# The norm between the mixer and the feed-forward part: one operation per tile for the integers, column arithmetic by pairs and halves, another order of the tensor work

### What does this kernel compute?

```python
def activation_quant(x):
    s = 127.0 / jnp.max(jnp.abs(x), axis=-1, keepdims=True)
    return jnp.clip(jnp.round(s * x), -128, 127) / s

def ternary_matmul(x, w):
    return jnp.matmul(x, jnp.sign(w).T)

# feed-forward; rms_norm(x) is (x - mean) / sqrt(var + 1e-8)
xq = activation_quant(rms_norm(x))
g = silu(ternary_matmul(xq, W_g)); u = ternary_matmul(xq, W_u)
return ternary_matmul(g * u, W_d)

# the model
x = layernorm(x + mixer(x))        # mixer ends in y @ out_proj_w.T, y: tokens x 4096
x = layernorm(x + ffn(x))          # tokens x 2048, hidden width 8192
```

### Which lines change?

- The scaled value is shifted by 1536 and written by one ScalarE operation per tile (128 x 2048) as f16; the eviction after the transposes takes the shift off again. VectorE's rounding operations and the two small buffers are gone; all 8 tiles have an integer buffer of their own, laid over regions that are free at that time.
- VectorE's column arithmetic is done for two tiles at once, ScalarE's roots and GpSimd's columns for four.
- Step sizes are spread by one f32 matmul of 512 columns per half of the tokens, in place of one of 128 columns per tile.
- The last projection pass runs one unit over all tiles and three tile by tile; the transposes stand between the tiles, from tile 3 on. Two of the second-round evictions move to VectorE.
- Two units instead of four are plain products; the scheme of seven products begins with the third.
- The raw residual is stored as soon as a tile's sum is made. GpSimd no longer norms it; in the first chunk's down passes VectorE does it on each loaded piece, ahead of the addition.
- The weight ring has five slots from the start; it had four in the projection.

The core of the diff (`tt` a token tile, `h` a half of the tokens, `m` gate or up columns of a unit):

```diff
+    LO = 2
+    Q0 = 1536.0
...
-    v_t = [at(196608 + j * 2048, 512, F32) for j in range(2)]
-    q_t = [at(200704, HID, F16), at(208128, HID, F16)]
+    q_t = [at((139264, 143360, 155648, 159744, 0, 4096, 8192, 12288)[tt], HID, F16) for tt in range(NTT)]
...
     def slot_of(n):
-        return n % 4 if n < 16 else (n - 16) % 5
+        return n % 5
 
     def before_in_slot(n):
-        if n < 4 or n == 20:
-            return None
-        return n - 4 if n < 20 else n - 5
+        return n - 5 if n >= 5 else None
...
-            dst = pb[tt][:, :].bitcast(F16)
+            dst = pb[max(tt - rnd, 0)][:, :].bitcast(F16)
             for k in range(8):
-                mm = te.transpose(dst[:, k * 128:(k + 1) * 128], q_t[tt % 2][:, (rnd * 8 + k) * 128:(rnd * 8 + k + 1) * 128],
-                                  ident16)
+                mm = te.transpose(dst[:, k * 128:(k + 1) * 128], q_t[tt][:, (rnd * 8 + k) * 128:(rnd * 8 + k + 1) * 128], ident16)
             mm.then_inc(qT_mm.mark(tt, rnd), 1)
 
-        def step_rows(tt):
+        def step_rows(h):
             t.wait_ge(f_const_v, 0)
-            t.wait_ge(nrm_v, tt, "diag")
-            t.wait_ge(qT_ev, tt, 1)
-            te.matmul(pb[tt][:, 0:128], ones32, diag32, start=True, stop=True).then_inc(step_mm.mark(tt), 1)
...
-            for u in range(4 if pn < 3 else 2):
+            for u in range(4 if pn < 3 else 1):
                 if pn or u >= 2:
                     project(te, t, pn, u, range(NTT))
-        t.wait_ge(unit_in[slot_of(14)], 14)
-        t.wait_ge(unit_in[slot_of(15)], 15)
+        for n in (13, 14, 15):
+            t.wait_ge(unit_in[slot_of(n)], n)
         for tt in range(NTT):
-            for n in (14, 15):
+            for n in (13, 14, 15):
                 for k in range(8):
                     mm = te.matmul(pb[tt][:, :], y_tile((n - 12) * 8 + k, tt), wop_r[slot_of(n)][:, k, :],
                                    start=False, stop=(n == 15 and k == 7))
             mm.then_inc(op_mm.mark(3, tt), 1)
-            if tt >= 3:
-                transposes((tt - 3) // 2, (tt - 3) % 2)
-        transposes(3, 0)
-        transposes(2, 1)
-        transposes(3, 1)
-        for tt in range(4):
-            step_rows(tt)
-        for q in range(4):
-            transposes(4 + q, 0)
-            standard(q)
-            transposes(4 + q, 1)
-            if q:
-                step_rows(3 + q)
-        step_rows(7)
-        for q in range(4, 8):
-            standard(q)
+            if tt == 3:
+                transposes(0, 0)
+            elif tt == 4:
+                transposes(0, 1)
+                transposes(1, 0)
+            elif tt == 5:
+                transposes(1, 1)
+                transposes(2, 0)
+            elif tt == 6:
+                transposes(2, 1)
+                transposes(3, 0)
+                transposes(3, 1)
+        step_rows(0)
+        standard(0, 0, 0)
+        transposes(4, 0)
+        transposes(4, 1)
+        standard(0, 0, 1)
+        transposes(5, 0)
+        transposes(5, 1)
+        standard(1, 0, 0)
+        transposes(6, 0)
+        transposes(6, 1)
+        transposes(7, 0)
+        transposes(7, 1)
+        standard(1, 0, 1)
+        step_rows(1)
+        for i in range(2):
+            for m in range(2):
+                standard(i, 1, m)
         for c in range(2):
-            lo = 4 if c == 0 else 0
+            lo = LO if c == 0 else 0
...
+            v.wait_ge(nrm_v, a, "amax")
+            ve.reciprocal(col("qs", a, 2), col("amax", a, 2)).then_inc(nrm_v.mark(a, "ramax"), 1)
+            v.wait_ge(nrm_v, a, "ramax")
+            ve.tensor_scalar(col("qs", a, 2), col("qs", a, 2), 127.0, None, ALU.mult).then_inc(nrm_v.mark(a, "qs"), 1)
+            v.wait_ge(nrm_v, a, "qs")
+            ve.tensor_mul(col("qb", a, 2), col("mean", a, 2), col("qs", a, 2)).then_inc(nrm_v.mark(a, "mq"), 1)
+            v.wait_ge(nrm_v, a, "mq")
+            ve.tensor_scalar(col("qb", a, 2), col("qb", a, 2), -1.0, Q0, ALU.mult, ALU.add).then_inc(nrm_v.mark(a, "qb"), 1)
+
+        def transposed(tt):
+            v.wait_ge(qT_mm, tt, 1)
+            ve.tensor_scalar(xq_r[1][tt // 4][:, :, (tt % 4) * 128:(tt % 4 + 1) * 128],
+                             pb[tt - 1][:, :].bitcast(F16).rearrange("p (k c) -> p k c", k=8), Q0, None,
+                             ALU.subtract).then_inc(qT_ev_v.mark(tt, 1), 1)
...
-            v.wait_ge(nrm_g, tt, "step")
-            if tt:
-                v.wait_ge(step_mm, tt - 1)
-            ve.tensor_scalar(diag32, ident32, col("step", tt), None, ALU.mult).then_inc(nrm_v.mark(tt, "diag"), 1)
-            v.wait_ge(step_mm, tt)
+            v.wait_ge(nrm_g, h, "step")
+            if h:
+                v.wait_ge(step_mm, 0)
+            ve.tensor_mul(diag32.rearrange("p (t c) -> p t c", t=4), ident32.unsqueeze(1).to_broadcast([128, 4, 128]),
+                          col("step", 4 * h, 4).unsqueeze(2).to_broadcast([128, 4, 128])).then_inc(nrm_v.mark(h, "diag"), 1)
+
+        def step_copy(h):
+            v.wait_ge(step_mm, h)
             v.wait_ge(op_mm, 3, NTT - 1)
-            ve.tensor_copy(step_row[:, tt * 128:(tt + 1) * 128], pb[tt][:, 0:128]).then_inc(step_ev.mark(tt), 1)
+            ve.tensor_copy(step_row[:, h * 512:(h + 1) * 512], pb[4 if h else 2][:, :]).then_inc(step_ev.mark(h), 1)
...
+            aggregate(tt)
+            if tt % 2:
+                norm_columns(tt - 1)
+            if tt == 6:
+                step_diag(0)
...
+        step_copy(0)
+        standard_post(0, 0, 0)
+        standard_post(0, 0, 1)
+        standard_post(1, 0, 0)
+        step_diag(1)
+        transposed(6)
+        transposed(7)
+        standard_post(1, 0, 1)
+        step_copy(1)
+        v.wait_ge(qT_ev, NTT - 1, 0)
...
+                    v.wait_ge(nrm_g, tt // 4, "kd")
                     if c == 0:
                         v.wait_ge(acc_in[n % 6], n)
                         dst = acc_t[n % 6]
+                        ve.tensor_scalar(dst, dst, col("rstd", tt), col("mr", tt), ALU.mult,
+                                         ALU.subtract).then_inc(dn_r.mark(pn, tt), 1)
+                        v.wait_ge(dn_r, pn, tt)
                     else:
                         v.wait_ge(r2_in[pn], 0)
                         dst = r2_t[tt][:, pn * 512:(pn + 1) * 512]
-                    v.wait_ge(nrm_g, tt, "kd")
+                    v.wait_ge(dn_mm, c, pn, tt)
                     ve.scalar_tensor_tensor(dst, bank_of(c, tt)[:, :], col("kd", tt), dst, ALU.mult,
                                             ALU.add).then_inc(dn_ev.mark(c, pn, tt), 1)
...
         def transposed(tt, rnd):
+            s.wait_ge(f_const_v, "q0")
             s.wait_ge(qT_mm, tt, rnd)
-            se.copy(xq_r[rnd][tt // 4][:, :, (tt % 4) * 128:(tt % 4 + 1) * 128],
-                    pb[tt][:, :].bitcast(F16).rearrange("p (k c) -> p k c", k=8)).then_inc(qT_ev.mark(tt, rnd), 1)
+            if tt == 4:
+                s.wait_ge(qT_mm, 2 * rnd + 1, 1)
+            se.activation(xq_r[rnd][tt // 4][:, :, (tt % 4) * 128:(tt % 4 + 1) * 128],
+                          pb[max(tt - rnd, 0)][:, :].bitcast(F16).rearrange("p (k c) -> p k c", k=8), AF.Identity,
+                          bias=minus_q0).then_inc(qT_ev.mark(tt, rnd), 1)
+
+        def quantize(tt):
+            s.wait_ge(nrm_v, tt - tt % 2, "qb")
+            if tt < 4:
+                mixer_done(s)
+            else:
+                s.wait_ge(unit_free, 12)
+            se.activation(q_t[tt], r_t[tt], AF.Identity, bias=col("qb", tt), scale=col("qs", tt)).then_inc(nrm_s.mark(tt, "q"), 1)
...
-        for tt in range(NTT):
-            s.wait_ge(nrm_v, tt, "qb")
-            for j in range(4):
-                if tt or j >= 2:
-                    s.wait_ge(nrm_v, *((tt, "q", j - 2) if j >= 2 else (tt - 1, "q", j + 2)))
-                se.activation(v_t[j % 2], r_t[tt][:, j * 512:(j + 1) * 512], AF.Identity, bias=col("qb", tt),
-                              scale=col("qs", tt)).then_inc(nrm_s.mark(tt, "v", j), 1)
-            norm_roots(tt)
-            if 2 <= tt < 5:
-                transposed(tt - 2, 0)
-                transposed(tt - 2, 1)
-            if tt == 5:
-                transposed(3, 0)
-                transposed(3, 1)
...
+        sign_unit(GU0)
+        sign_unit(GU0 + 1)
+        quantize(0)
+        quantize(1)
+        transposed(0, 0)
+        transposed(0, 1)
+        transposed(1, 0)
+        quantize(2)
+        quantize(3)
+        transposed(1, 1)
+        transposed(2, 0)
+        norm_roots(0)
+        transposed(2, 1)
+        transposed(3, 0)
+        transposed(3, 1)
+        quantize(4)
+        quantize(5)
+        transposed(4, 0)
+        transposed(4, 1)
+        quantize(6)
+        quantize(7)
+        norm_roots(1)
+        for m in range(2):
+            gate_silu(0, 0, m, 0, (s1_t, v2_t)[m][0])
         transposed(5, 0)
+        transposed(5, 1)
+        transposed(6, 0)
+        transposed(7, 0)
```

(136 more changed lines are left out.)

143 lines of the change are left out of this document (43 added, 100 removed).

### Where does the old version spend its time?

How to read it: one execution, slowest core, us unless ns; L and a number is a source line. 1 busy time by engine, 2 the same in 40 slices (tenths; PEclk the granted TensorE clock), 3 DMA queues, 4 the chain that set the end, 5 groups by cost and what they waited for, 6 DMA issues and landing times.

```text
span 2513.7 us, 37578 instructions; the slowest of 8 cores (2496.5 to 2513.7 us)
## 1 busy us (share of the span) xinstructions
PE 2347.9 (93%) x12880; PEld 1143.2 (45%) x12880; DVE 1422.9 (57%) x2258; ACT 1054.3 (42%) x1048; POOL 105.6 (4%) x189
## 2 busy tenths in 40 slices
PE   4698999999999999997379999999998999999998
PEld 1355555555555554443234444444443444444443
DVE  0677878787887882434427677720115777662223
ACT  0465666666666660003433444442213444443220
POOL 1000000000000000001100000000000000000000
PEclk8899999999999999998689999999999999999999
DMA  9443343424343338533154455456774554448533
GB/s 148 71 93 76 88 102 79 111 76 113 78 105 85 96 94 176 127 68 101 67 100 86 86 90 93 85 105 134 144 162 93 90 92 86 84 86 188 113 67 134
DMA packets 62264, 256.08 MB, mean 102 GB/s; under 512 B 7040, under 2 KB 15680, under 8 KB 40448
## 3 DMA queue, kind: packets, MB, share of 16 engines
q0 software_dynamic: 29712, 160.80, 36.8%
q1 hardware_dynamic: 32368, 92.87, 11.3%
HBM read 388.95 MB, written 25.49 MB: 165 GB/s over the span
## 4 chain that ended last, share of the span: by engine, by line
PE 85%; DMA 7%; DVE 3%; ACT 2%; issue 2%; DVEq 0%; SPq 0%; POOL 0%; ACTq 0%; another core or an unknown queue 0%; POOLq 0%
PE pb L316 25%; PE pb L500 25%; PE pb L555 12%; PE pb L454 4%; PE pw L555 4%; PE pw L500 4%; PE pb L494 2%; PE pw L362 2%; DMA space<-x_q 2%; DMA space<-x_tok 2%; PE pw L454 1%; PE pw L346 1%; DMA space<-a_dram 1%; DMA acc_dram<-space 1%; PE pb L333 1%
## 5 line engine op out<-in xcount | busy, mean ns | idle before, releaser
L316 PE MATMUL pb<-space 128*128 128x512 bf16 (+1 forms) x3184 | 710.1, 380 | 3.5 <-DMA space<-wip 3.5
L500 PE MATMUL pb<-space 128*128 128x512 f16 x2880 | 634.7, 380 | 10.0 <-ACT space L1193 8.8
L316 PEld LDWEIGHTS pb<-space 128*128 128x128 bf16 x3184 | 304.4, 99 | 354.6 <-issue 10.3
L1172 ACT ACTIVATE space<-space 128x4096 f16<-128x4096 bf16 x96 | 345.7, 3606 | 269.4 <-DMA space<-wd 236.6
L500 PEld LDWEIGHTS pb<-space 128*128 128x128 f16 x2880 | 282.1, 98 | 352.6 <-issue 15.6
L555 PE MATMUL pb<-space 128*128 128x512 f16 x1536 | 336.6, 379 | 0.0
L636 DVE SCALAR_TENSOR_TENSOR space<-space 128x1024 f32<-128x1024 bf16 x201 | 257.9, 1283 | 14.5
L1180 ACT ACTIVATE space<-space 128x512 f16<-128x512 f32 x128 | 80.7, 631 | 431.4 <-DVE space L851 431.4
L555 PEld LDWEIGHTS pb<-space 128*128 128x128 f16 x1536 | 150.3, 98 | 181.2
L1006 DVE SCALAR_TENSOR_TENSOR space<-pw,space 128x512 f32<-128x512 f32 x16 | 12.0, 750 | 293.3 <-PE pw L555 276.4
L454 PE MATMUL pb<-space 128*128 128x512 bf16 x672 | 150.8, 384 | 9.1 <-DVE space L806 8.6
(11 more groups left out here) (170 smaller groups left out, 2345.5 us busy)
## 6 DMA issues: line engine op xcount, KB each, us to landing
space<-wgu POOLq DMA_DIRECT2D x64, 1024.0 KB, 8.2
space<-wip POOLq DMA_DIRECT2D x33, 1024.0 KB, 8.5
space<-a_dram SPq DMA_DIRECT2D x64, 512.0 KB, 5.5
space<-wd POOLq DMA_DIRECT2D x32, 1024.0 KB, 8.7
space<-wop POOLq DMA_DIRECT2D x16, 1024.0 KB, 8.3
space<-x_q POOLq DMA_DIRECT2D x4, 2048.0 KB, 50.9
space<-dec_dram SPq DMA_DIRECT2D x32, 256.0 KB, 4.0
space<-x_tok SPq DMA_DIRECT2D x8, 1024.0 KB, 37.0
```

What stands on the lines that cost most here:

```text
L316: mm = te.matmul(out[:, 0:n], wv[:, k, lo:lo + 128], x_f[:, k, t0:t0 + n], start=(k == 0), stop=(k == NKC - 1))
L500: mm = te.matmul(bank[:, :], lhs[:, k, off:off + 128], rhs[:, k, :], start=(start and k == 0), stop=(stop and k == 7), skip_group_check=no ...
L1172: se.sign(slot_f16[slot_of(n)], slot_bf[slot_of(n)]).then_inc(wsign.mark(n), 1)
```

### What were the times without the change?

| | |
|---|---|
| time, median of 3 | 2510.2 us (2509.25 to 2511.01) |
| profiled execution, its own time | 2515.28 us |
| span of its slowest core | 2513.7 us |
| spans of the 8 cores | 2496.5 to 2513.7 us |
| mean granted TensorE clock | 0.972 to 0.974 |
| TensorE matmul busy | 2347.9 us (93%) |
| VectorE busy | 1422.9 us (57%) |
| ScalarE busy | 1054.3 us (42%) |
| GpSimd busy | 105.6 us (4%) |
| share of the chain that ended last | PE 85%, DMA 7%, DVE 3%, ACT 2%, issue 2% |

### What was predicted before the run?

TensorE bounds the kernel nearly everywhere; the 191.9 us stretch shrinks to 113.2 us of tensor work, so 2510.2 - 78.7 + 6 us for remaining waits gives 2437.5 us. Predicted 2437 us, range 2425 to 2455.

### What happened to the run time?

Change in run time: -2.8%.

| | before | changed |
|---|---|---|
| time, median | 2510.2 us (3) | 2434.9 us (4) |
| profiled execution, span of its slowest core | 2513.7 us | 2432.3 us |
| mean span of its 8 cores | 2504.4 us | 2423.3 us |
| mean granted TensorE clock | 0.972 to 0.974 | 0.984 to 0.987 |
| TensorE busy, of the slowest core | 2347.9 us (93%) | 2332.2 us (96%) |

The account below looks back on a forecast made before the run.

Parts of the forecast that it names:

- The comparison: Stretch between shared projection and seven-product units, lengthened by one projection unit of 13.8 us: 191.9 us to compare.
- 192 projection and 128 plain matmuls: TensorE's matmul work in the new order of the stretch, at 1.73/8 us each: 69.2 us.
- Transposes: TensorE's 16 rounds of transposes in the stretch, at 0.85 us each: 13.6 us.
- Step rows: TensorE's step row matmuls in the stretch, same columns as before: at most 8 x 0.78, 6.2 us.
- The allowance of 6 us: TensorE waits expected to stay in the stretch, from ScalarE's order and the third unit's sign: 6 us.
- ScalarE's order: ScalarE's order around tiles 4 to 7, expected to leave TensorE waits; part of the 6 us allowed.
- the sign of the third unit: Wait for the third unit's sign, its load starting only when projection ends; part of the 6 us.
- the two units that now come after it: Two more units use seven products, adding 24.2 us for both to the 89.0 us of tensor work.
- The forecast gain: Time off the whole kernel: 78.7 us if TensorE never waited, less 6 us for waits that stay.
- VectorE's added work on the loaded pieces: VectorE's extra operation in the down passes, before the wait for products: should cost about nothing.
- The way to the other side: ScalarE becomes a serial chain, TensorE at half clock, late weight loads: 90 us over forecast, 2527 us; slower 0.02.

### Why the forecast held

The forecast was 2437 us; the measured median is 2434.9 us.

**The main cause** is that TensorE no longer waits for the tile chain between the projection and the feed-forward part. In that stretch it sat idle for 68.7 of 178 us, at a mean granted clock of 0.79; in the changed kernel it is idle for 2.9 of 84 us, at 0.96. With the same work counted on both sides (the stretch from the second projection unit of the last pass to the seven-product units), that took 79.8 us off the stretch on core 7 and 83.2 us as the mean of the eight cores. The largest single part is the one ScalarE operation per tile. Put alone into the old kernel (with a third integer buffer) it shortened the stretch by 35.6 us (mean of the cores 36.7) and the time from 2510.2 to 2478.8 us. With the scaling in quarters and VectorE's rounding put back into the changed kernel, which keeps its eight integer buffers, the stretch grew by 15.4 us (16.7) and the time to 2449.4 us.

**Why one operation did so much.** In the old kernel VectorE's rounding was busy for 17.7 us and idle before it for 30.8 us: 18.8 for transposes that still read one of only two integer buffers, 12.0 for ScalarE's quarters. The row is of core 7 (busy us, mean ns, idle before it):

```profile
L834 DVE TENSOR_SCALAR space<-space 128x512 f16<-128x512 f32 x32 | 17.7, 568 | 30.8 <-PE pb L471 14.7 <-ACT space L1209 12.0 <-PE pw L471 4.1
```

The next tile's eviction stood behind that work in VectorE's program, and tiles came 9.8 us apart. With rounding gone they came 5.0 us apart. How much of this is fewer operations and how much the third buffer was not tried alone, but the gaps allow an estimate: 8.1 us between the first three tiles, which find a free buffer, and about 12 us for four more, each with a rounding that waits 3.5 to 3.7 us for transposes. Of the 33.7 us that the eight evictions gained, some 19 would then be the back and forth with ScalarE and some 15 the wait for a buffer. The 15.4 us in the changed kernel, where no tile waits for a buffer, fit the first figure.

**The sum, step by step.**
- The comparison began 191.9 us before the seven-product units. The last piece of the shared projection only begins at 1142.17 us and ends at 1143.90, so 190.2 was right: 1.7 us too much.
- 192 projection and 128 plain matmuls at 0.216 us, 69.2 us, held: three projection units of a tile took 5.18 us and a plain piece of 16 took 3.45 us at the full clock.
- Transposes had been sized at 0.85 us for eight, a row at the half clock. At the full clock they took 0.45, so 7.2 us and not 13.6: the term that was furthest off. The Trainium skill (TensorE: Matmul & The Clock Gate, "Wait — 56ns, not 53.3ns?") has 106.7 ns from one 128-column matmul to the next at 1.2 GHz and 55.6 ns at 2.4 GHz; this trace agrees with both, at 106 and 56 ns.
- Step rows had been bounded by 6.2 us; two matmuls of 512 columns took 0.86 us each, 1.7 us.
- The allowance of 6 us was right in size on core 7. The stretch took 84.2 us there, and the work above sums to 78.1, which leaves 6.1: 2.8 us in two waits for ScalarE's evictions, and the rest in the transposes and the plain piece behind them, where the granted clock was 0.50. On the five cores whose clock did not fall, 3.6 us were left. Of the two waits that the allowance was meant for, ScalarE's order came (the evictions stood behind a table load of 1.28 us and two activations); the sign of the third unit did not, as TensorE has no wait for a sign in the changed kernel.
- The two errors of size in transposes and step rows were 10.9 us too cautious. On core 7 the stretch then gave 188.2 - 84.2 = 104.0 us, less 24.2 us for the two units that now come after it, and the span fell by 77.3 us. The forecast gain had been 72.7 us.
- That the median came within 2.6 us of the forecast is in part luck. The stretch gained 79.8 us on core 7 and 83.2 us as the mean of the eight cores, 7 to 10 us more than forecast. In the profiled executions the mixer reached the stretch 2.3 us later than before (mean of the eight cores), and the medians differ by 75.3 us where the profiled executions differ by 81.5.
- VectorE's added work on the loaded pieces, 32 x 0.54 us, cost nothing, as forecast: all of TensorE's waits in those passes were 10.7 us before and 10.2 us after on core 7.

**What the forecast did not name.** The weight load of the third unit stood in GpSimd's queue behind its norm work. Issuing it earlier in the old kernel took 11.7 us off the stretch by itself (14.0 as the mean of the eight cores). With the one operation as well the two gave 49.2 us (50.5), close to the sum of each alone. Of the 83.2 us that the whole change took off the mean stretch, 32.7 are left for everything else. Of these, 3.5 us are plain arithmetic (two units at 27.7 us as plain products against 24.2). Moving the transposes behind the last projection tile again cost 12.7 us (10.4 on core 7). Taking three projection units tile by tile instead of two was worth about 1.2 us. If these add up, the rest, about 15 us, lies with the columns by pairs, the step rows by halves, the two evictions on VectorE and the transposes between half-size plain pieces; it was not divided further.

**The way to the other side** was ScalarE as one serial chain. It did not come about: ScalarE was busy for 46 of the 84 us, and its strict order held TensorE up in one place only, for 2.8 us. A whole-tile scaling took 2.09 us, against 4 x 0.81 = 3.2 in quarters. The Trainium skill (ScalarE: Activation LUTs, "What ACT_TABLE_LOAD costs") states 186 ns plus 0.833 ns an element, and 93 ns for each operand that is a column; an estimate from it is 2.08 us for 2048 elements and 0.80 us for 512, and the trace agrees (2090 and 802 ns).

### What carries over to other kernels?

When a tile passes through two engines in turns by way of small shared buffers, count not only the operations but what the in-order engine behind them cannot start: removing 17.7 us of VectorE's work, with a third buffer, shortened the stretch by 35.6 us. Look for loads that stand in an engine's queue behind work which they don't need; moving two of them was worth 12 to 14 us at no cost. When work is moved out of a stretch with many waits, size it at the full clock: rows from a stalled stretch were nearly twice too long here.

### What did the runs show of the hardware?

With five weight slots in the projection in place of four, one more 1 MB load runs beside the loads of the residual: on core 7 two weight loads were issued at 954.4 us where the kernel before issued one at 956.1. The chain's wait for the residual on core 7 was 39.5 to 41.7 us in the four kernels with four slots and 45.3 to 49.5 us in the four with five; the means of the eight cores are 41.2 to 42.4 and 47.0 to 47.8, though single cores overlap (39.3 to 48.6 and 44.9 to 49.8). TensorE's wait for the first evictions of the projection was 7.9 to 9.0 us on core 7 with four slots and 9.8 to 11.7 us with five, and the stretch began at 1136.8 to 1138.3 and 1140.6 to 1141.5 us (means of the eight cores), a small loss within the gain. That the fifth load is the reason was read from the traces and not tried alone.

Whether TensorE's clock falls at a short wait differs from core to core. In the changed kernel all cores show the same two waits of TensorE, 2.8 us together, before the last transposes. On five cores the clock stayed full and the plain piece behind them took 3.61 us; on the other three it fell to the half, and the piece took 4.8, 4.8 and 6.1 us.

The same program part also reached the same point at different times: on core 7 the stretch began at 1131.4 us in one kernel and at 1142.2 in another whose code ahead of it was the same. Spans of single cores differ by 17 us in the profiled execution of the kernel before. A difference of some microseconds between two kernels is better read from the stretch that was changed than from the whole.
